# One POOL operation per quantisation, intermediates in PSUM and another order in a two-layer conditioned transformer kernel

## The chip, the cores and the metric

The kernel runs on the 8 cores of one Trainium2 chip. Each core takes 2 of the 16 sequences and holds all weights; the cores don't exchange anything. The metric is the device time of the slowest core in microseconds. Before the change the median of 3 runs is 189.05 us (188.75 to 189.33).

## The reference

Two layers on x of 16 x 256 x 256 (batch, positions, features), conditioned on a side input t and on c, each 16 x 256. The first layer (L0) is fp32: `cond = concat(t, c) @ Wc + bc` gives six modulation vectors; `x = x + a1 * softmax(QK^T / 16) V` with modulated layer norm ahead of it, then `x = x + a2 * gelu(gelu(h @ W1 + b1) @ W2 + b2)` with a hidden width of 1024.

The second layer (L1) is made of bitlinear products:

```
xn = x * rsqrt(mean(x^2) + 1e-8) * nw
s  = 127 / max(max|xn|, 1e-5);  xq = clip(round(xn * s), -128, 127) / s
y  = xq @ ternary(w).T          # ternary(w) = clip(round(w / mean|w|), -1, 1) * mean|w|
```

It first makes six modulation rows from c alone, by five such products with a gated unit and an RMS norm between them (called ada0 to ada5 in the kernel; the last, wa4, is 1536 x 1536). Then, for each sequence: `mx = layernorm(x) * (1 + sc) + sh`; `i, f, g = bitlinear(mx)` with three weights; `f = sigmoid(f)`, `i = silu(i) * (1 - f)`; the scan `o_t = f_t o_(t-1) + i_t` over the 256 positions; `o = rmsnorm(o) * silu(g)`; `x = x + gate * bitlinear(o)`; then `my` from a second modulated layer norm, `u = silu(gate) * value` from a 256 x 2048 product, and `x = x + gate * bitlinear(u)` with K = 1024.

## The kernel before

**Tiling.** A core's two sequences are batches 0 and 1 for L0 (256 positions each, all stages on 128 partitions). For L1 they become four units of 128 positions each: units 0 and 1 are the halves of sequence 0, 2 and 3 of sequence 1. In an entry such as `am_m:3` the number behind the colon is the batch or the unit. Every unit has two PSUM banks (UNIT_BANKS), "bank 0" and "bank 1" of the unit. Buffers of units alternate by parity, so unit 2 uses unit 0's.

**Order.** There is no loop. ORDER is one list, written out, of 587 entries; each of the five engines walks it and issues only the entries that are its own (run_pipeline, L87), in that order. Every dependence is a semaphore wait within the entry. So an engine that waits in one entry holds up all entries of its own that follow. SyncE (SP) issues all DMAs in the same way.

**Weights.** For each ternary weight: sum of absolute values (`abs_*`, ScalarE or VectorE), a product with ones for the sum over partitions (`sum*`, TensorE), `mean*`, a scaled copy that rounds to integers (`round_*`, on VectorE, ScalarE or POOL), and clamping (`tern_*`, `t0` to `t11` for wa4, VectorE). The last ada product (`ada5_mm0`, `ada5_mm1`) needs all of it; `ada5_y0` scales its first half, `spread00` and `spread01` (L1733) copy the rows onto all partitions by products with an identity, and `rows00` and `rows01` move them from PSUM to SBUF. mx_a of a sequence needs its rows.

**The steps of one unit in L1**, each with its engine: `ln3_moments` (VectorE), `ln3_rstd` (POOL, L547 and L549), `mx_a` and `mx_b` (VectorE, L916 and L923), `sq_a` (ScalarE, sum of squares, L783), `z_i z_f z_g` (POOL, times the norm's weights), `am_*` (VectorE, maximum of absolute values, L932), `a_rstd` (POOL), `scales_ifg` (VectorE), `round_*` (ScalarE), `qT_*` (TensorE, transposes), `int_*` (to bf16 integers), `yi yf yg` (TensorE, L1405), `si th sg` (ScalarE, silu, tanh, silu with the dequantisation scale dq, L802), `forget` (VectorE, L1050), `fT_mm ipT_mm` (TensorE, L1400), `fT`, `scan` (VectorE, L1062), `ob`, `sq_so`, `so_rstd`, `vv` (L1071). Then the quantisation o and `yo`, `gate_o`, `x4`; `ln4_*`, `my_a my_b`; the quantisation m; `gates0 val0 gates1 val1` (TensorE, 512 columns each, L1594), `silu0 silu1` (ScalarE), `u0 u1` (VectorE, L1109); the quantisation u (1024 wide), `y_mm`, `gate_u`, `x5` (POOL, L656), `store`.

**A quantisation** (kinds a for i, f and g together, o, m, u) has its scalars in columns of the dictionary QN. ScalarE makes the sum of squares ss; POOL's q_rstd makes ve = ss + eps (L591), r = ve^-0.5 (L593) and fl = ve * r (L599), for kind a also rw = r times the weights' means (L598); VectorE's `scales` makes dx = max(am / 127, fl) (L943), the dequantisation scale dq (L948, L951) and then the quantisation scale qs = 1 / dx (L952), for which ScalarE's round_* (L825, L833) waits.

**Banks.** yi goes to bank 1, yf to bank 0, yg to bank 1 once si has read it; fT to bank 0, ipT to bank 1 once sg has read it.

## Time and profile before

| | |
|---|---|
| median of 3 runs | 189.05 us |
| the profiled execution's own time | 187.86 us |
| its span, core 2 (first to last instruction) | 186.1 us |
| spans of the 8 cores | 180.9 to 186.1 us |
| busy in the span: TensorE, VectorE, ScalarE, POOL | 135.6, 123.9, 109.8, 94.1 us |
| loaded from HBM | 26.4 MB |

The profile is of one execution, told for its slowest core. PE is TensorE's products, PEld its weight loads, DVE VectorE, ACT ScalarE, POOL GpSimd, SP SyncE. PEclk is the granted TensorE clock, 1.00 being 2.4 GHz and 0.50 being 1.2 GHz. L numbers are lines of the kernel. A square bracket behind an instruction is its engine's idle time before it and what ended it. The page's line of slices shows the loads filling the DMA engines for about the first half of the span, and TensorE fullest between 60 and 110 us.

### The profile page before, as it was taken

The numbers are of one execution on the slowest core, as the hardware profiler recorded it, in microseconds if no ns is written. First come the engines' busy times: TensorE is split into PE (matmuls) and PEld (weight loads), VectorE is DVE, ScalarE is ACT, GpSimd is POOL, SyncE is SP. The second block draws the span as 40 slices with busy tenths as digits, with TensorE's granted clock in tenths as the row PEclk, the third lists the DMA queues.
The fourth block names the chain that finished last, engine by engine and source line by source line (L and its number), as shares of the span: only waits on it lengthen the run. The fifth ranks groups of instructions, "written<-read, shape, count | busy, mean of one in ns | idle before, by whom it ended". The sixth has DMA issues, their size and how long they took to land. (4 is left out here: it accounts for less than half of the span.)

```text
span 186.1 us, 2669 instructions; the slowest of 8 cores (180.9 to 186.1 us)
## 1 busy us (share of the span) xinstructions
PE 135.6 (73%) x777; PEld 89.5 (48%) x779; DVE 123.9 (67%) x355; ACT 109.8 (59%) x207; POOL 94.1 (51%) x177
## 2 busy tenths in 40 slices
PE   0159799877889999897798998675678646375552
...
DMA packets 5390, 27.09 MB, mean 146 GB/s; under 512 B 640, under 2 KB 1152, under 8 KB 3712
## 3 DMA queue, kind: packets, MB, share of 16 engines
...
q8 instruction: 6, 0.10, 0.2%
...
## 5 line engine op out<-in xcount | busy, mean ns | idle before, releaser
L683 ACT ACTIVATE tern_wm<-arena 128x1536 bf16<-128x1536 f32 (+5 forms) x17 | 25.0, 1470 | 3.7 <-DMA arena<-wm_dram 2.2
L1501 PE MATMUL bank<-arena,w 128*128 128x256 f32 x64 | 18.0, 441 | 1.9 <-ACT arena L720 1.3
L1394 PE MATMUL bank<-identh,arena 128*128 128x128 f16 x72 | 10.2, 273 | 9.9 <-ACT arena L833 9.6
L1646 PE MATMUL bank<-arena,feat 128*2 128x512 f32 (+1 forms) x32 | 13.5, 581 | 4.2 <-DMA arena<-Wc_dram 4.2
L1501 PEld LDWEIGHTS bank<-arena,w 128*128 128x128 f32 x64 | 13.8, 223 | 5.4 <-issue 1.7
L1594 PE MATMUL bank<-tern_wm,arena 128*128 128x512 bf16 x30 | 13.1, 558 | 3.7 <-ACT arena L792 2.3
L1512 PE MATMUL bank<-arena,w 128*128 128x256 f32 x64 | 14.3, 382 | 1.3 <-ACT arena L767 1.3
L1394 PEld LDWEIGHTS bank<-identh,arena 128*128 128x128 f16 x72 | 6.1, 118 | 15.8 <-ACT arena L833 13.3
L1512 PEld LDWEIGHTS bank<-arena,w 128*128 128x128 f32 x64 | 12.0, 190 | 3.0 <-ACT arena L767 0.9
L534 POOL TENSOR_SCALAR ada_ve_b<-ada_ss_b 128x2 f32<-128x2 f32 x6 | 1.1, 191 | 24.0 <-DVE ada_ss_b L1286 24.0
L697 ACT ACTIVATE cond_rows<-bank 2x512 f32<-2x512 f32 (+1 forms) x4 | 1.7, 472 | 18.2 <-PE bank L1646 18.2
L561 POOL TENSOR_TENSOR ln_ve<-ln_mv,eps_ln 128x2 f32<-128x2 f32 x4 | 1.0, 249 | 21.7 <-DVE ln_mv L901 21.7
L609 POOL TENSOR_TENSOR arena<-arena 128x512 f32<-128x512 f32 x2 | 3.2, 1622 | 16.4 <-DVE arena L1185 16.2
L1192 DVE TENSOR_REDUCE absum<-arena 128x1 f32<-128x1536 f32 (+1 forms) x5 | 10.8, 2166 | 0.0
L690 ACT ACTIVATE arena<-arena,winv 128x1536 int16<-128x1536 f32 (+1 forms) x6 | 10.5, 1784 | 0.3 <-DVE winv L1211 0.3
L1433 PE MATMUL bank<-arena 128*128 128x256 f32 x32 | 9.7, 454 | 0.7 <-ACT arena L756 0.7
L1646 PEld LDWEIGHTS bank<-arena,feat 128*2 128x2 f32 x32 | 2.8, 92 | 14.1 <-issue 12.6
L783 ACT ACTIVATE arena<-arena 128x256 bf16<-128x256 f32 (+1 forms) x12 | 7.5, 625 | 3.3 <-DVE arena L923 1.7
L618 POOL TENSOR_TENSOR arena<-arena,rows 128x256 f32<-128x256 f32 x12 | 9.0, 766 | 0.5 <-DVE arena L923 0.5
L1405 PE MATMUL bank<-tern_wm,arena 128*128 128x256 bf16 x32 | 5.8, 343 | 4.3 <-DVE arena L1041 2.4
L1227 DVE TENSOR_SCALAR arena<-arena,winv 128x1536 int16<-128x1536 f32 (+3 forms) x8 | 8.7, 1096 | 0.1
L1400 PE MATMUL bank<-ident,arena 128*128 128x128 f32 x24 | 6.2, 361 | 3.3 <-DVE arena L1062 1.7
...
## 6 DMA issues: line engine op xcount, KB each, us to landing
...
```

The source lines that it names most:

```text
L618: gp.tensor_tensor(z3[j][b.p], mx[b.p], nrow[("ni", "nf", "ng")[j]], ALU.mult).then_inc(s["z3_ready"], 1)
L683: sc.activation(weight_junk[:, 2 * H * C - size:2 * H * C], x, ACT.Abs, accum_out=absum[:, j:j + 1]).then_inc(s["absum_act"], 1)
L690: sc.activation(out, place, ACT.Copy, scale=winv[:, j:j + 1]).then_inc(s["rounded_act"], 1)
L783: sc.activation(junk[k][b.p], src(b), ACT.Square, scale=scale, accum_out=ss[:, column_of(b)]).then_inc(s[ready], 1)
L1192: ve.tensor_reduce(absum[:, j:j + 1], summand(n), AX.X, ALU.add, apply_absolute_value=True).then_inc(s["absum_dve"], 1)
L1227: ve.tensor_scalar(out, place, winv[:, j:j + 1], None, ALU.mult).then_inc(s["rounded_dve"], 1)
L1394: last = te.transpose(unit_bank(b, which).bitcast(f16)[:, a * P:(a + 1) * P], zh[:, (first + a) * P:(first + a + 1) * P, 0], identh[:, :])
L1433: last = te.matmul(bank[bk_][:, j * D:(j + 1) * D], xT[:, k, j * P:(j + 1) * P], w[:, k, :], start=k == 0, stop=k == K - 1)
L1501: last = te.matmul(bank[3 - q % 2][:, m * S:(m + 1) * S], w1[:, k, (2 * q + m) * P:(2 * q + m + 1) * P], h2T[:, k, :], start=k == 0, stop= ...
L1512: last = te.matmul(bank[3][:, c * S:(c + 1) * S], w2[:, k, c * P:(c + 1) * P], g[:, k, :], start=k == 0, stop=k == HC - 1)
L1594: last = te.matmul(unit_bank(b, which), qTm[b.p][:, k * P:(k + 1) * P], tern["wm1"][:, k, col:col + 512], start=k == 0, stop=k == C - 1)
L1646: last = te.matmul(bank[bk_][0:NB, 0:hi - lo], tcT[:, k * NB:(k + 1) * NB], wc[:, k, 3 * D * h + lo:3 * D * h + hi], start=k == 0, stop=k ...
```

## The change

Five edits that come together:

1. q_rstd on POOL is one operation, the power. eps enters as one more column of the tile of which the squares are summed (mx, vv, my and u get a tail column, written by a VectorE memset in units 0 and 1 alone). VectorE's scales make the reciprocal of the root themselves; dx is a tensor_scalar with the reciprocal as scalar operand; qs comes before dq, and the consumers wait for the second or the third step accordingly. Constants are rescaled (STEP in place of FLOOR), and the columns of a unit lie side by side.
2. The first modulation step (mx_a, my_a) writes to PSUM (`shifted`), mx_b and my_b read it there.
3. si writes silu(i) to the upper half of the unit's bank 1 (`upper`), forget reads it there.
4. yg goes to bank 0 once fT has been read (wait for fT_ready in place of si_ready), sg reads bank 0; ipT_mm no longer waits for sg, ob does.
5. ORDER is another permutation of the same entries; spread10 waits for mx_b of units 0 and 1.

```diff
+
+        def upper(b):
+            return unit_bank(b, 1)[:, D:2 * D]
+
+        SHIFTED_AT = ((5, D), (1, D), (3, 0), (3, D))
+
+        def shifted(b, k):
+            if k == 4:
+                return upper(b)
+            bk_, at = SHIFTED_AT[b.i]
+            return bank[bk_][:, at:at + D]
...
-            def q_rstd(b, k, eps):
+            def q_rstd(b, k):
...
-                gp.tensor_tensor(q["ve"][:, col], q["ss"][:, col], eps[:, 0:1], ALU.add).then_inc(ready, 1)
-                wait(pool, ready, b, 1, 3)
-                gp.tensor_tensor(q["r"][:, col], q["ve"][:, col], neg_half[:, 0:1], ALU.pow).then_inc(ready, 1)
...
-                if k == "a":
-                    if b.i == 0:
-                        pool.wait_ge(s["wmean_ifg_ready"], 1)
-                    gp.tensor_tensor(q["rw"][:, :, b.p], q["r"][:, col].broadcast_to([P, 3]), wmean_ifg[:, :], ALU.mult)
-                gp.tensor_tensor(q["fl"][:, col], q["ve"][:, col], q["r"][:, col], ALU.mult).then_inc(ready, 1)
+                gp.tensor_tensor(q["r"][:, col], q["ss"][:, col], neg_half[:, 0:1], ALU.pow).then_inc(ready, 1)
...
+                    x = src(b)
+                    sc.activation(junk[k][b.p][:, 0:x.shape[-1]], x, ACT.Square, scale=scale,
...
+                    sc.activation(upper(b) if out is None else out[b.p], unit_bank(b, which)[:, 0:D], func,
+                                  scale=QN["a"]["dq"][:, b.p, j:j + 1]).then_inc(s[ready], 1)
...
+                "sq_a": sum_squares("a", lambda b: mx_and_tail[b.p][:, 0:D + 1], "mx_ready", 2, 2, QN["a"]["ss"], "qa_ss", "qa_r"),
...
-                "si": activated("yi_mm", si, 0, 1, ACT.Silu, "si_ready", "ip_ready"),
+                "si": activated("yi_mm", None, 0, 1, ACT.Silu, "si_ready"),
                 "th": activated("yf_mm", th, 1, 0, ACT.Tanh, "th_ready", "ip_ready", "fT_mm"),
-                "sg": activated("yg_mm", sg, 2, 1, ACT.Silu, "sg_ready", "sgg_ready"),
+                "sg": activated("yg_mm", sg, 2, 0, ACT.Silu, "sg_ready", "sgg_ready"),
...
+            def tail_written(b, x, width):
+
+                if b.i < 2:
+                    n = {"D": D, "H": H}[width]
+                    ve.memset(x[b.p][:, n:n + 1], TAIL_VALUE[width])
+
+            def modulated_a(b, k, src, rows, ready):
 
                 wait(dve, s[f"ln{k}_moments"], b, 2, 2)
-                ve.scalar_tensor_tensor(out=out[b.p], in0=src, scalar=LN[k][1][:, b.p, 0:1], in1=rows[:, 1, :],
+                ve.scalar_tensor_tensor(out=shifted(b, k), in0=src, scalar=LN[k][1][:, b.p, 0:1], in1=rows[:, 1, :],
...
-                ve.scalar_tensor_tensor(out=out[b.p], in0=out[b.p], scalar=LN[k][3][:, column_of(b)], in1=rows[:, 0, :],
+                ve.scalar_tensor_tensor(out=out[b.p], in0=shifted(b, k), scalar=LN[k][3][:, column_of(b)], in1=rows[:, 0, :],
...
                 q, steps_, p = QN[k], s[f"q{k}_steps"], b.p
+                root, floor = q["r"][:, p:p + 1], q["floor"][:, p:p + 1]
+                wait(dve, s[f"q{k}_r"], b)
+                ve.reciprocal(floor, root).then_inc(s[f"q{k}_floor"], 1)
...
-                wait(dve, s[f"q{k}_r"], b, 3, 3)
-                ve.scalar_tensor_tensor(out=q["dx"][:, :, p], in0=q["am"][:, :, p], scalar=1.0 / 127.0,
-                                        in1=q["fl"][:, p:p + 1].broadcast_to([P, J]),
-                                        op0=ALU.mult, op1=ALU.max).then_inc(steps_, 1)
+                wait(dve, s[f"q{k}_floor"], b)
+                dx, qs, dq = (q[n][:, p, :] for n in ("dx", "qs", "dq"))
+                ve.tensor_scalar(dx, q["am"][:, p, :], floor, 1.0 / 127.0, ALU.max, ALU.mult).then_inc(steps_, 1)
                 wait(dve, steps_, b, 1, 3)
+                ve.reciprocal(qs, dx).then_inc(steps_, 1)
                 if J == 1:
-                    ve.scalar_tensor_tensor(out=q["dq"][:, :, p], in0=q["dx"][:, :, p], scalar=step, in1=q["r"][:, p:p + 1],
+                    ve.tensor_scalar(dq, dx, root, step, ALU.mult, ALU.mult).then_inc(steps_, 1)
+                else:
+                    if b.i == 0:
+                        dve.wait_ge(s["wmean_ifg_ready"], 1)
+                    ve.scalar_tensor_tensor(out=dq, in0=dx, scalar=root, in1=wmean_ifg[:, :],
                                             op0=ALU.mult, op1=ALU.mult).then_inc(steps_, 1)
-                else:
-                    ve.tensor_tensor(q["dq"][:, :, p], q["dx"][:, :, p], q["rw"][:, :, p], ALU.mult).then_inc(steps_, 1)
-                ve.reciprocal(q["qs"][:, :, p], q["dx"][:, :, p]).then_inc(steps_, 1)
...
-                ve.scalar_tensor_tensor(out=ip[b.p], in0=th[b.p], scalar=1.0, in1=si[b.p], op0=ALU.subtract,
+                ve.scalar_tensor_tensor(out=ip[b.p], in0=th[b.p], scalar=1.0, in1=upper(b), op0=ALU.subtract,
...
-                ve.scalar_tensor_tensor(out=out[b.p], in0=unit_bank(b, 0)[:, 0:D], scalar=QN[k]["dq"][:, 0, column_of(b)],
+                wait(dve, s[f"q{k}_steps"], b, 3, 3)
...
             def yg(b):
                 ternary_made(b, "wg")
                 wait(pe, s["qTg_ready"], b)
-                wait(pe, s["si_ready"], b)
-                unit_product(b, 1, qT3[2], tern["wg"], C, s["yg_mm"])
+                wait(pe, s["fT_ready"], b)
+                unit_product(b, 0, qT3[2], tern["wg"], C, s["yg_mm"])
...
             def ipT_mm(b):
                 wait(pe, s["ip_ready"], b)
-                wait(pe, s["sg_ready"], b)
                 turned_unit(b, 1, ip, s["ipT_mm"])
 
             def ob(b):
                 wait(pe, s["oT_ready"], b)
+                wait(pe, s["sg_ready"], b)
                 turned_unit(b, 0, oT, s["ob_mm"])
 
...
+                    if h == 1 and b == 0:
+
+                        pe.wait_ge(s["mx_ready"], 2 * T)
...
```

Of the order, the pieces with which the prediction deals, by engine:

```
SP      before  qkv cond1 x:1 bcv g1 p0 p4 p1 p5 w1 p2 p3 w2 g2 g3 rows
        after   qkv bcv x:1 g1 cond1 p0 p1 w1 p4 p5 p2 p3 w2 g2 rows g3
TensorE before  k_mm:0 sum0 q_mm:0 ada0_mm cond_mm1 v1_mm:0 ada1_T ada1_B s_mm:0 ada1_mm cond_T1 v0_mm:0 sum1
        after   sum0 q_mm:0 ada0_mm v1_mm:0 ada1_T k_mm:0 v0_mm:0 ada1_B s_mm:0 ada1_mm sum1 cond_mm1
TensorE before  xn2T:1 up0:1 up1:1 spread00 up2:1 up3:1 sum3 down0:1 down1:1 spread01 qT_i:0
        after   xn2T:1 spread00 up0:1 up1:1 up2:1 up3:1 spread01 down0:1 down1:1 qT_i:0
VectorE before  gate2:0 x3:0 ln3_moments:0 mean2 ada5_y0 ln3_moments:1 t6 tern_wg round_r9 mx_a:0
        after   gate2:0 ada5_y0 x3:0 ln3_moments:0 mean2 ln3_moments:1 round_r7 mx_a:0
VectorE before  gate2:1 int_f:0 x3:1 tern_wi ln3_moments:2 scales_ifg:1 ... int_f:1 forget:0 mx_a:3 scan:0 round_wm1
        after   scales_ifg:1 tern_wo tern_wi tern_wg int_f:0 mean3 gate2:1 round_wm1 x3:1 output_steps ln3_moments:2 forget:0
VectorE before  my_b:3 u0:2 am_m:3 u1:2 quant_m:3 z_u:2 am_u:2 quant_u:2 u0:3
        after   my_b:3 am_m:3 quant_m:3 u0:2 u1:2 z_u:2 u0:3 am_u:2 u1:3 quant_u:2
TensorE before  gates1:2 val1:2 qTm_mm:3 gates0:3
        after   gates1:2 qTm_mm:3 val1:2 gates0:3
POOL    before  ln2_rstd:1 ln2_norm:1 round_r6 round_wo round_wf round_wg round_r11 ln3_rstd:0
        after   round_r6 ln2_rstd:1 ln2_norm:1 round_r11 ln3_rstd:0
```

## Rows read from the trace of the kernel before

**Rows 1.** Spans and mean granted clock of the cores.
```profile
core 0: 181.0 us, clock 0.824
core 2: 186.1 us, clock 0.794
```
**Rows 2.** Busy time by stretch, core 2: stretch, length, busy by engine (instructions), clock, DMA, GB/s.
```profile
60.00:111.00 51.00, 46.02 (x297) 38.74 (x295) 38.96 (x98) 40.59 (x68) 31.72 (x36) 0.93 0.48 163
111.00:155.00 44.00, 29.27 (x222) 17.67 (x222) 39.26 (x109) 33.60 (x84) 34.96 (x70) 0.75 0.00 1
155.00:186.00 31.00, 16.48 (x71) 7.02 (x72) 15.93 (x43) 12.33 (x23) 13.00 (x26) 0.56 0.05 17
```
**Rows 3.** The same view, 40 to 60 us, of core 2, then of core 0.
```profile
40.00:60.00 20.00, 17.42 (x89) 13.18 (x86) 12.21 (x52) 12.00 (x19) 4.38 (x12) 0.57 1.00 337
40.00:60.00 20.00, 16.64 (x108) 12.96 (x107) 14.78 (x58) 15.89 (x25) 5.29 (x14) 0.83 0.99 339
```
**Rows 4.** Scalar steps: shortest, median, longest ns; first and last start. Then two timeline rows.
```profile
L943 DVE SCALAR_TENSOR_TENSOR qa_dx<-qa_am,qa_fl x4: 148/351/618, 106.7 to 131.0; 128x3 f32<-128x3 f32 x4
L952 DVE RECIPROCAL qa_qs<-qa_dx x4: 164/166/170, 107.4 to 131.7; 128x3 f32<-128x3 f32 x4
L943 DVE SCALAR_TENSOR_TENSOR qo_dx<-qo_am,qo_fl x4: 152/187/577, 127.0 to 154.9; 128x1 f32<-128x1 f32 x4
L943 DVE SCALAR_TENSOR_TENSOR qm_dx<-qm_am,qm_fl x4: 148/159/709, 136.3 to 167.6; 128x1 f32<-128x1 f32 x4
L948 DVE SCALAR_TENSOR_TENSOR qm_dq<-qm_dx,wstep,qm_r x4: 219/398/647, 137.0 to 167.7; 128x1 f32<-128x1 f32 x4
130.86 0.72 POOL L639 TENSOR_TENSOR arena<-arena 128x256 f32<-128x256 f32 x1
131.05 0.55 DVE L943 SCALAR_TENSOR_TENSOR qa_dx<-qa_am,qa_fl 128x3 f32<-128x3 f32 x1
```
**Rows 5.** Timeline, core 2: start, us, instruction; the quantisation m of unit 2.
```profile
158.91 0.19 POOL L591 TENSOR_TENSOR qm_ve<-qm_ss,eps_D 128x1 f32<-128x1 f32 x1
158.99 0.42 DVE L932 TENSOR_REDUCE qm_am<-arena 128x1 f32<-128x256 f32 x1 [0.45 <-POOL arena L644]
159.18 0.55 POOL L593 TENSOR_TENSOR qm_r<-qm_ve,neg_half 128x1 f32<-128x1 f32 x1
159.81 0.19 POOL L599 TENSOR_TENSOR qm_fl<-qm_ve,qm_r 128x1 f32<-128x1 f32 x1
160.84 0.15 DVE L952 RECIPROCAL qm_qs<-qm_dx 128x1 f32<-128x1 f32 x1
```
**Rows 6.** Timeline: the quantisation u of unit 3.
```profile
175.74 1.21 DVE L932 TENSOR_REDUCE qu_am<-arena 128x1 f32<-128x1024 f32 x1
177.58 0.15 DVE L952 RECIPROCAL qu_qs<-qu_dx 128x1 f32<-128x1 f32 x1
```
**Rows 7.** Groups of instructions: shapes, count, busy us, mean ns, idle before.
```profile
L1071 DVE SCALAR_TENSOR_TENSOR arena<-bank,so_r,arena 128x256 f32<-128x256 f32 x4 | 1.9, 478 | 0.2 <-POOL so_r L549 0.2
L916 DVE SCALAR_TENSOR_TENSOR arena<-arena,ln_mv 128x256 f32<-128x256 f32 x8 | 3.8, 479 | 0.2
L802 ACT ACTIVATE arena<-bank,qa_dq 128x256 f32<-128x256 f32 x12 | 5.5, 466 | 3.3 <-PE bank L1405 3.3
```
**Rows 8.** Timeline: up0:1, tern_wg and spread00.
```profile
89.38 6.77 PE L1501 MATMUL bank<-arena,w 128*128 128x256 f32 x16 [1.11 <-ACT arena L720]
95.04 4.25 DVE L1235 TENSOR_SCALAR tern_wg<-tern_wg 128x512 bf16<-128x512 int16 x1 [2.99 <-POOL tern_wg L583]
95.99 1.50 PE L1733 MATMUL bank<-ident,ada_rows 128*128 128x128 f32 x12
```
**Rows 9.** Timeline: the scales of m of unit 3, behind u1:2 on VectorE.
```profile
165.20 0.41 DVE L932 TENSOR_REDUCE qm_am<-arena 128x1 f32<-128x256 f32 x1
166.88 0.75 DVE L1109 SCALAR_TENSOR_TENSOR arena<-bank,qm_dq,arena 128x512 f32<-128x512 f32 x1 [1.28 <-PE bank L1594]
167.55 0.15 DVE L943 SCALAR_TENSOR_TENSOR qm_dx<-qm_am,qm_fl 128x1 f32<-128x1 f32 x1
```

More of the change, by code:

```diff
@@ new lines @@
+abs_a4 g0:0 g1:0 ada5_T up1:0 row_sums:1 ada5_s ada5_r ada5_B probT:1 abs_a6 ada5_q up2:0 abs_a7 g2:0 round_r0 sum4 up3:0
+av_mm:1 mean4 round_r1 g3:0 round_r4 round_r2 abs_wi round_r3 down0:0 t0 x2:1 round_r6 ln2_rstd:1 load_g3 round_r5 abs_wf
+down1:0 t1 round_r8 abs_wg t2 t3 t4 t5 ln2_moments:1 ada5_mm0 gelu2:0 abs_wo h2T:1 gate2:0 ln2_norm:1 ada5_y0 back:0 sum2
+round_r11 x3:0 ln3_moments:0 xn2T:1 spread00 up0:1 mean2 ln3_moments:1 round_r7 rows00 ln3_rstd:0 mx_a:0 round_r10 g0:1 t6
+ln3_rstd:1 weight_steps mx_b:0 up1:1 negated_gn z_i:0 mx_a:1 sq_a:0 up2:1 z_f:0 mx_b:1 t7 a_rstd:0 sq_a:1 g1:1 abs_wm2 g2:1 t8
@@ L258, in build_program @@
         used[1] = AW23
-        x4, my, zm = (by_parity(D) for _ in range(3))
-        junk = {k: by_parity(D, bf16) for k in ("so", "o")}
+        x4, zm = (by_parity(D) for _ in range(2))
+        my_and_tail = by_parity(D + TAIL)
+        junk = {k: by_parity(D + TAIL, bf16) for k in ("so", "o")}
         used[1] = PAIRS * O6
```

158 lines of the change are left out of this document (79 added, 79 removed).

## The prediction

> **What bounds the kernel now.** I read the spans of the cores first. The slowest, core 2, spans 186.1 us and core 0 only 181.0, at mean clocks of 0.794 and 0.824 [rows 1]. Then the busy time by stretch on core 2 [rows 2]. From 60 to 111 us TensorE is busy 46.0 of 51 us at clock 0.93, while VectorE works 39.0: the fp32 products of the first layer set the end there, and the ternary layer's units 0 and 1 are being quantised beside them. From 111 to 155 us, TensorE falls to 29.3 of 44 and VectorE is busy 39.3 of 44 (89%): a VectorE-bound stretch in which four units overlap. From 155 to 186 nobody is above 53%: a chain of latencies, units 2 and 3 through the MLP. So an edit pays in full in the last stretch if it lies on the chain, about by VectorE's share in the middle one, and hardly at all before 111 us unless it moves TensorE. The difference between cores arises early: from 40 to 60 us core 2 had a granted clock of 0.57 and core 0 0.83, for nearly the same TensorE work [rows 3]. Neither the chain of waits nor any group of instructions at the end explains the 5 us between these cores.
>
> **One POOL operation per quantisation.** There are 16 quantisations (four kinds, four units). Before, POOL adds eps, takes the power -0.5 and multiplies back: for m of unit 2 that runs from 158.91 to 160.00 [rows 5], 1.09 us; only the power is left, 0.55 us. eps now comes in as a 257th (1025th) column of the summed tile, which costs ScalarE one element and VectorE eight small memsets. In exchange VectorE makes a reciprocal of its own (164 to 170 ns by the nearest row, qa_qs in [rows 4]), and the reciprocal that ScalarE waits for is made before the dequantisation scale instead of after it. For m of unit 2: the root could end at 158.91 + 0.55 = 159.46, the maximum ends at 158.99 + 0.42 = 159.41 [rows 5]; reciprocal, dx and qs in line, at some 0.2 us each from start to start, end at about 160.1 against 160.84 + 0.15 = 160.99. That is -0.9 us, the largest case (POOL late, one step stretched). The smallest is u of unit 3: there the maximum ends at 175.74 + 1.21 = 176.95 and qs is done at 177.73 [rows 6]; from 176.95 dx and qs in line end at about 177.4, -0.35. I take -0.9, -0.35 and -0.35 for the three quantisations (m, then o and u by the small case) that the last units pass behind one another: **-1.6 us in the tail**, bounds -0.8 and -2.7.
>
> **Steps that waited for POOL.** The small steps of the scales show stretches: qa_dx up to 618 ns where its minimum is 148 (twice: +0.47 and, as the median of 351 tells, +0.40), qo_dx +0.43, qm_dx +0.56, qm_dq +0.43 and (median 398) +0.36, while the reciprocal with a single input never leaves 164 to 170 [rows 4]. Each stretched one ends with a POOL operation that ran when it started, as qa_dx at 131.05 + 0.55 with POOL's 130.86 + 0.72 [rows 4]. Between 111 and 155 us that is 0.47 + 0.40 + 0.43 + 0.56 + 0.43 = 2.3 us of VectorE. The change gives dx a column as scalar instead of a second tensor; only the a-kind dq keeps two tensors. Against it stand nine more reciprocals in that stretch, 9 x 0.2 = 1.8 us. So VectorE gains only 0.5 us there; the shorter POOL chain and qs ahead of dq give latency at three places of a unit's path, about 0.35 each, so -1.0. The Trainium skill (SBUF — State Buffer, "Who interferes with whom") says that a VectorE instruction with two SBUF inputs and a GpSimd instruction that reads SBUF exclude one another, whoever is first; the trace agrees, with 618 against 148 ns. The same page would also give a gain for mx_b and forget, whose first input now lies in PSUM; I count none, because the sum must stand on rows.
>
> **PSUM places.** mx_a writes its result to PSUM, mx_b reads it there; ScalarE writes silu(i) there and forget reads it. Reading: a scalar_tensor_tensor of 256 columns takes 478 ns with an input in PSUM and 479 with all in SBUF [rows 7]: 0. A write of VectorE into PSUM isn't in the trace; by that same pair I take 0, with bounds of -0.1 and +0.1 us an operation, eight operations, -0.8 to +0.8. The rule that speaks against the change is in the Trainium skill (VectorE: DVE Perf Modes, the section on the TRN2 errata): a fixed 120 cycles for a PSUM source against 58 for an SBUF one. The rows show 1 ns the other way, so the measurement decides; an estimate by the page, eight operations of 62 cycles at 0.96 GHz, would be +0.5 us.
>
> **g in bank 0.** The g product now waits until fT has left bank 0, and ob waits for sg. In return ipT no longer waits for sg, whose activation takes 0.47 us [rows 7], so the scan can start sooner. Behind the g product in TensorE's queue stand ipT and products of the neighbour unit; behind ob's wait the neighbour's transposes. Product, activation and two hand-overs make about 1.2 us, the scan behind ipT covers most of it. Bounds: -0.5 a unit (the wait for sg goes) and +0.6 (all of it bare beyond the scan). I take +0.3 on the two units on the path, with the memsets and the extra semaphores **+0.8 in all**.
>
> **The order, before 111 us.** spread00 (1.50 us of TensorE) goes from behind up1:1 to ahead of up0:1, where TensorE idles 1.11 us for h2T [rows 8]. But VectorE now makes ada5_y0 before x3:0, which xn2T:1 waits for, and POOL's round_r6 stands ahead of ln2_norm:1. I take -1.1 + 0.6 = **-0.5**. The load of the second half of Wc goes behind the wa2/wa3 loads, cond_mm1 behind sum1; p4 and p5 wait for it. p0, p1 and w1 queue ahead of them, so the DMA engines stay fed. cond_mm1 covered the wait for ada1; v0_mm and k_mm now do. I count 0, bounds -1.5 and +2.5.
>
> **The order, from 89 to 155 us.** rows00 exists some 6 us earlier, so mx_a:0, the maxima and both scales of units 0 and 1 run before TensorE is free. VectorE's tern_wg, which took 4.25 us at 95.04 beside a rounding of POOL [rows 8], goes behind the scales. That costs nothing now, since TensorE is the bound, and the new place doesn't matter either; what it brings is that scales_ifg:1, tern_wi and unit 1's roundings leave the stretch from 111 on, some 0.8 us of VectorE and one wait of the unit-1 chain. Against it round_wm1 now stands ahead of x3:1 and forget:0. Net **-0.8**; bounds -3 and +2. With the 0.5 and 1.0 above, the middle stretch gives -2.3.
>
> **The order in the tail.** Unit 3's maximum is done at 165.20 + 0.41 = 165.61, yet its scales start at 167.55 because u1:2, waiting for its product until 166.88, is ahead in VectorE's queue [rows 9]. The new order has quant_m:3 ahead of u0:2. That is up to -1.9 us for unit 3, at the price of u0:2 and thus val1:2 being later by up to 1. I take **-1.0**, bounds 0 and -1.9.
>
> **Sum**: -0.5 - 2.3 - 1.6 - 1.0 + 0.8 = -4.6 us. The profiled execution took 187.86 us (a span of 186.1 and 1.8 around it), 1.2 under the median of the runs shown; from 187.86 it would be 183.3, from the median of 189.05 it is 184.5.
>
> **Rivals.** (a) *The gain stays in other waits.* Sixteen POOL steps fewer, but the order decides who is behind whom: if in the VectorE-bound stretch only the net 0.5 us is paid and the tail is set by the maxima (-0.35 three times), with +0.8 for g, the rest is -0.8: 188.3. For it: VectorE's sum hardly changes. Against it: the 1.94 us of unit 3's idle quantisation is in plain sight. (b) *Slower: the low-clock stretch of TensorE grows.* Between 28 and 57 us the new order takes away cond_mm1 as filler in front of ada1 and puts it behind sum1, which waits for ScalarE's sums over wa2 and wa3. In the trace, cores whose clock fell to half for longer between 40 and 60 us (mean 0.57 against 0.83) are 5.1 us later at the end [rows 1, 3]. If every core idles there and runs at half clock for as long again as core 2 did, another 5 us come, and with -2.6 of gains left on the rest that is +2.4: 191.5. It decides from about 5 us more of TensorE at half clock than core 2 has. Against it: loads of wa2 and wa3 come earlier by the 1.5 MB that moved behind. (c) *The same mechanism the other way*: no core has the long low stretch, so all finish like core 0, and with half of the gains the kernel comes to about 180.5. (d) *The change doesn't do what it says*: the steps of the scales are stretched as before, since something else than the second tensor makes them wait: the 2.3 us come back, 186.8; this lies within the forecast's range.
>
> **Chances.** Forecast (182 to 187.5) 0.56; (a) 0.15; (b) or another in-order wait of that size 0.19; (c) 0.10. Within 0.3% (about 0.6 us, what a measurement of this kernel can tell from no change) falls a third of (a), 0.05; slower is (b), 0.19; faster the rest, 0.76. The range for 8 in 10 is 180.8 to 189.8, which takes in (a), most of (c) and a small part of (b).
>
> **What would show it.** After: POOL has one operation per quantisation, 36 operations fewer (16 times eps and product, four times rw); no dx above 0.2 us; mx_a:0 near 92 us and unit 1's scales done before 111; TensorE's last down product no later than 110; ob:0 not waiting over 0.3 us for sg; qTm_mm:3 no longer idle for u1:2. I am wrong if the 111 to 155 us stretch keeps its 44 us in spite of this, if VectorE writes to PSUM take over 0.6 us, or if the clock from 40 to 60 us is under 0.57 on most cores.

## The result and the profile after

After the change the kernel takes 180.3 us (median of 4 runs, 179.5 to 180.6), before it 189.2 us (188.8 to 190.1) on the same chip: a ratio of 0.952, 95% interval 0.947 to 0.957. A second comparison (after_again, below) gave 0.955 (0.948 to 0.962). The forecast was 184.5 us with a range from 180.8: the direction is right, the gain of 8.9 us is nearly twice the 4.6 that was forecast, and it lies just outside the range. Some executions are in a slower state, in which some cores show a lower granted clock: all ratios leave them out, but the traces of after_again, g_si_back, old_early and psum_back, used below, are of such executions.

The page of the changed kernel, head and busy times:

```profile
span 178.3 us, 2670 instructions; the slowest of 8 cores (174.8 to 178.3 us)
PE 126.8 (71%) x777; PEld 86.5 (49%) x779; DVE 123.1 (69%) x379; ACT 108.0 (61%) x206; POOL 85.2 (48%) x139
```

The same stretches as in [rows 2], now on core 4, the slowest:

```profile
60.00:111.00 51.00, 45.25 (x298) 38.33 (x296) 39.51 (x107) 39.81 (x70) 28.22 (x29) 0.93 0.49 170
111.00:155.00 44.00, 28.14 (x217) 17.43 (x214) 39.80 (x133) 33.55 (x82) 33.12 (x53) 0.82 0.01 4
155.00:178.00 23.00, 11.60 (x51) 5.21 (x52) 12.71 (x33) 10.54 (x18) 7.87 (x11) 0.65 0.05 17
```

Fixed stretches hide the gain, as VectorE (third busy figure) is still at 90% from 111 to 155 us; only more gets done in it. So I cut at events that both kernels have: the end of x3:1 (first layer done for unit 1), the end of x4:0, the end of x4:2, the end of x5:3 (last result). Before, core 2, by these cuts:

```profile
113.28:131.58 18.30, 13.01 (x138) 9.59 (x138) 16.31 (x46) 13.07 (x36) 14.41 (x31) 0.76 0.00 1
131.58:155.93 24.35, 15.58 (x80) 7.87 (x80) 21.59 (x63) 18.88 (x44) 20.64 (x41) 0.71 0.00 1
155.93:183.89 27.96, 15.72 (x66) 6.25 (x65) 15.57 (x40) 11.73 (x22) 12.22 (x24) 0.56 0.04 15
```

After, core 4:

```profile
112.66:127.40 14.74, 10.02 (x61) 7.00 (x60) 13.54 (x52) 12.81 (x34) 13.39 (x23) 0.80 0.01 2
127.40:150.53 23.13, 13.78 (x81) 7.29 (x80) 21.30 (x69) 17.77 (x43) 16.83 (x26) 0.90 0.00 1
150.53:176.00 25.47, 14.28 (x65) 6.70 (x64) 16.01 (x44) 11.87 (x22) 10.76 (x17) 0.62 0.04 16
```

x3:1 ends at nearly the same time (113.28 and 112.66), and behind it 42.65 us become 37.87 up to x4:2, and 27.96 become 25.47 in the tail. In the middle VectorE was idle for 4.75 of 42.65 us (16.31 + 21.59 busy); now it is idle for 3.0 of 37.87, and it is busy 3.1 us less. Over all eight cores the medians are: x3:1 at 110.7 before and 110.0 after; x3:1 to x4:2 42.7 and 38.3; x4:2 to x5:3 27.8 and 25.7. Below, **middle** and **tail** mean these two medians for each kernel. They leave out what happens before x3:1, where kernels with the same instructions differ by up to 2 us.

But x3:1 is not a neutral mark. It reads what `back:1`, TensorE's last transposes of the first layer, has made, and the new order has the 2.35 us of round_wm1 ahead of it in VectorE's queue. Before, core 2 (back:1, x3:1), then after, core 4 (round_wm1, back:1, x3:1):

```profile
111.90 0.65 PE L1413 MATMUL bank<-ident,arena 128*128 128x128 f32 x4 [0.22 <-DVE arena L1009]
112.59 0.69 DVE L1015 TENSOR_TENSOR arena<-bank,arena 128x512 f32<-128x512 f32 x1 [0.56 <-PE bank L1413]
```

```profile
109.72 2.35 DVE L1255 TENSOR_SCALAR tern_wm<-arena,winv 128x4096 int16<-128x4096 f32 x1
110.02 0.61 PE L1441 MATMUL bank<-ident,arena 128*128 128x128 f32 x4
111.98 0.68 DVE L1036 TENSOR_TENSOR arena<-bank,arena 128x512 f32<-128x512 f32 x1
```

On the medians x3:1 ends 0.7 us behind back:1 before and 2.0 after. From the end of back:1 to the last result 71.3 us become 66.1. So of the 7.1 us that the last result comes earlier (medians 181.3 and 174.2), 5.2 lie behind the first layer and 1.9 ahead of it; counted by x3:1 it is 6.4 and 0.7. The 1.9 (back:1 at 110.0 and 108.1) is not sure to be the change's: in after_ipT_late, old_tail and qs_last, which have after's order up to there, back:1 ends at 110.1 to 110.3. The last column of the table counts from back:1.

### The profile page after: what moved, and what is told of

Same layout as the page of the kernel before. It is cut to its first block, busy times and chain, and to the rows that moved or that the text cites. A ratio compares the mean times of both kernels' runs of the same rounds, so it can differ in the third digit from the quotient of the medians.

```text
span 178.3 us, 2670 instructions; the slowest of 8 cores (174.8 to 178.3 us)
## 1 busy us (share of the span) xinstructions
PE 126.8 (71%) x777; PEld 86.5 (49%) x779; DVE 123.1 (69%) x379; ACT 108.0 (61%) x206; POOL 85.2 (48%) x139
## 4 chain that ended last, share of the span: by engine, by line
DMA 24%; PE 24%; DVE 20%; issue 15%; POOL 8%; ACT 4%; SPq 2%; POOLq 1%; DVEq 0%; ACTq 0%
DMA arena<-wa_dram 24%; PE bank L1540 9%; PE bank L1454 3%; PE bank L1674 3%; PE bank L1529 2%; PE bank L1461 2%; DVE arena L1255 2%; POOL arena L659 1%; DVE qu_am L949 1%; DVE ln_st L919 1%; POOL arena L647 1%; POOL arena L664 1%; POOL arena L652 1%; DVE tern_wm L1263 1%; POOL ln_rstd L565 1%
## 5 line engine op out<-in xcount | busy, mean ns | idle before, releaser
L1674 PE MATMUL bank<-arena,feat 128*2 128x512 f32 (+1 forms) x32 | 12.7, 556 | 6.6 <-DMA arena<-Wc_dram 6.6
L1529 PE MATMUL bank<-arena,w 128*128 128x256 f32 x64 | 15.3, 385 | 1.1 <-ACT arena L775 1.0
L1540 PE MATMUL bank<-arena,w 128*128 128x256 f32 x64 | 15.8, 410 | 0.0
L1255 DVE TENSOR_SCALAR arena<-arena,winv 128x1536 int16<-128x1536 f32 (+3 forms) x8 | 12.7, 1584 | 2.1 <-ACT arena L698 2.0
L1540 PEld LDWEIGHTS bank<-arena,w 128*128 128x128 f32 x64 | 13.1, 206 | 2.2
L1622 PE MATMUL bank<-tern_wm,arena 128*128 128x512 bf16 x30 | 10.3, 458 | 5.0 <-ACT arena L801 1.8
L1529 PEld LDWEIGHTS bank<-arena,w 128*128 128x128 f32 x64 | 11.6, 190 | 3.3 <-issue 1.9
L599 POOL TENSOR_SCALAR arena<-arena,winv 128x1536 int16<-128x1536 f32 x2 | 8.3, 4164 | 8.6 <-DVE arena L1255 8.6
L801 ACT ACTIVATE arena<-bank 128x256 bf16<-128x256 f16 (+1 forms) x16 | 6.8, 433 | 5.0 <-PE bank L1422 5.0
L728 ACT ACTIVATE arena<-bank,mod_shift,mod_scale 128x256 f32<-128x256 f32 x8 | 4.1, 558 | 7.8 <-PE bank L1441 4.8
L1441 PE MATMUL bank<-ident,arena 128*128 128x128 f32 x32 | 5.6, 302 | 4.1 <-POOL arena L590 1.9
L907 DVE BATCH_NORM_STATS2 ln_st<-arena 128x6 f32<-128x256 f32 x8 | 3.0, 415 | 8.0 <-DMA arena<-x_dram 8.0
```

The costliest lines, as they stand in the source:

```text
L599: gp.tensor_scalar(out, place, winv[:, j:j + 1], None, ALU.mult).then_inc(s["rounded_pool"], 1)
L801: sc.activation(out[b.p][:, 0:size], unit_bank(b, which).bitcast(f16)[:, 0:size], ACT.Copy, bias=-BIAS16).then_inc(s[ready], 1)
L1255: ve.tensor_scalar(out, place, winv[:, j:j + 1], None, ALU.mult).then_inc(s["rounded_dve"], 1)
L1529: last = te.matmul(bank[3 - q % 2][:, m * S:(m + 1) * S], w1[:, k, (2 * q + m) * P:(2 * q + m + 1) * P], h2T[:, k, :], start=k == 0, stop= ...
L1540: last = te.matmul(bank[3][:, c * S:(c + 1) * S], w2[:, k, c * P:(c + 1) * P], g[:, k, :], start=k == 0, stop=k == HC - 1)
L1622: last = te.matmul(unit_bank(b, which), qTm[b.p][:, k * P:(k + 1) * P], tern["wm1"][:, k, col:col + 512], start=k == 0, stop=k == C - 1)
```

## The experiments

Each kernel was compared with the kernel before on its own chip; the other columns come from one trace of each kernel, so small differences say little: after and after_again are the same kernel and differ by 0.5 us in the sum, and the cores of one trace differ by 0.3 to 2.5.

| kernel | ratio to before (95%) | middle | tail | sum | from back:1 |
|---|---|---|---|---|---|
| before | 1 | 42.7 | 27.8 | 70.6 | 71.3 |
| after | 0.952 (0.947 to 0.957) | 38.3 | 25.7 | 64.1 | 66.1 |
| after_again | 0.955 (0.948 to 0.962) | 38.5 | 26.0 | 64.6 | 66.5 |
| new_steps_old_order | 0.999 (0.996 to 1.001) | 43.1 | 27.6 | 70.6 | 71.3 |
| old_code_new_order | 1.004 (1.001 to 1.006) | 44.1 | 26.8 | 71.2 | 73.1 |
| new_steps_new_order | 0.987 (0.984 to 0.990) | 41.7 | 25.7 | 67.4 | 69.3 |
| g_si_back | 0.976 (0.968 to 0.983) | 42.8 | 25.5 | 68.3 | 70.3 |
| g_sg_first | 0.993 (0.988 to 0.997) | 42.4 | 26.3 | 68.8 | 70.6 |
| after_ipT_late | 0.977 (0.971 to 0.984) | 40.5 | 25.7 | 66.4 | 68.3 |
| steps_back | 188.3 us against 190.2, without an interval | 41.4 | 27.2 | 68.6 | 70.6 |
| pool_chain | 0.994 (0.990 to 0.997) | 41.7 | 27.3 | 69.0 | 70.8 |
| two_tensors | 0.969 (0.964 to 0.975) | 38.6 | 26.2 | 64.8 | 66.8 |
| qs_last | 0.975 (0.968 to 0.983) | 38.9 | 26.2 | 65.0 | 66.9 |
| psum_back | 0.971 (0.966 to 0.976) | 38.5 | 26.0 | 64.5 | 66.6 |
| si_back | 0.961 (0.952 to 0.971) | 38.8 | 25.6 | 64.3 | 66.4 |
| old_early | 0.984 (0.979 to 0.989) | 38.6 | 25.8 | 64.3 | 66.4 |
| old_hand | 0.985 (0.980 to 0.989) | 38.9 | 26.3 | 65.1 | 68.5 |
| old_mid | 1.013 (1.010 to 1.017) | 46.8 | 26.3 | 73.0 | 75.0 |
| old_tail | 0.975 (0.972 to 0.979) | 38.2 | 27.5 | 65.7 | 67.6 |
| x3_first | 0.979 (0.974 to 0.985) | 40.5 | 26.0 | 66.5 | 67.2 |

(The sum is the median of the cores' own sums, so it can differ from the two columns by some tenths.)

Ratio and sum do not always agree. qs_last, two_tensors and psum_back come within 1 us of after in the sum, yet their ratios are 0.969 to 0.975, which is 3 to 4 us more than after's; of the rest 1 to 2 us lie ahead of x3:1 (at 111.1 to 112.2, in after at 110.0). The kernel after was not run in the same comparisons, so whether that rest belongs to the kernels or to the chips is open. The prices below are read from the sums, and hold for what lies behind x3:1 alone.

### Which part brings the time: each alone

The new steps (one POOL operation, extra column, VectorE's reciprocal) put into the kernel before; the new order put into the kernel before; both together without g in bank 0 and without PSUM places. In the new order with g in bank 1 three places had to move:

```
 g in bank 1, new order:
- ... yg:1 sq_so:0 ... sg:1 ...          + ... yg:1 sg:1 sq_so:0 ...
- ipT_mm:2 ... sg:2     ipT_mm:3 ... sg:3  + sg:2 ipT_mm:2 ... sg:3 ipT_mm:3
```

> The kernel before with one part of the change alone: one POOL operation per quantisation (extra column, reciprocal on VectorE, qs ahead of dq). Order as before, g in bank 1, silu(i) and the modulation steps in SBUF. Before is 189.2 and after 180.3 us on the runs so far. Theory F (the split that the forecast used): this part gives its own terms, -1.6 in the tail and -1.5 in the middle, so about 186.1. Theory O (the gain is the order's): the old order keeps the shortened steps behind the same instructions, 187.5 or more. Theory I (steps and order only pay together): 188.5 to 189.

> The kernel before with the new order alone. Since the g product is still in bank 1 here, ipT waits for sg; so ipT of units 2 and 3 stands behind sg of the same unit, and sg of unit 1 directly behind its g product. Theory F: the order's terms of the forecast, -0.5 -0.8 -1.0, so about 186.9. Theory O: the order alone brings 6 of the 8.9 us, about 183. Theory I: 188 or more.

> Both parts, new steps and new order (with the same repair for ipT and sg), but g in bank 1 and everything in SBUF as before. The difference from the kernel after is the PSUM places and the bank of g. Theory F: g in bank 0 costs +0.8, PSUM places 0, so this kernel is 0.8 faster than after, about 179.5. Theory G (the bank of g is where the missing gain comes from, since the scan no longer waits for sg): 182 to 183.

Neither alone gains anything: sums of 70.6 and 71.2 against 70.6, and from back:1 the new order alone even loses 1.8 us (73.1 against 71.3). Together they bring 3.2 us (2.0 from back:1, and 2.5 by the ratio), and the places of g, silu(i) and the modulation steps another 3 (67.4 becomes 64.1, or 64.6 in after_again). So the parts don't add up; theory I was right, and the forecast's sum of independent terms was wrong in kind. What became of POOL's saved time in the old order is to be seen in its trace, core 1, POOL:

```profile
122.26 0.19 POOL L577 TENSOR_TENSOR so_ve<-so_ss,eps_o 128x1 f32<-128x1 f32 x1 [2.25 <-ACT arena L806]
...
126.25 0.55 POOL L621 TENSOR_TENSOR qo_r<-qo_ss,neg_half 128x1 f32<-128x1 f32 x1 [0.54 <-ACT arena L806]
...
130.62 0.74 POOL L661 TENSOR_TENSOR arena<-arena 128x256 f32<-128x256 f32 x1 [0.47 <-DVE arena L1117]
```

POOL's busy time behind x3:1 falls from 47.3 to 41.2 us, but from 113 to 185 us it now waits 9.6 us for ScalarE, where it waited 6.3, and 22.4 for VectorE, where it waited 15.2 (before on core 2): the old order keeps those inputs as late as they were.

### g in bank 0: the position of ipT

g_si_back undoes g in bank 0 (and silu(i) in PSUM, which can't lie in the bank that the g product writes) with the repair above. g_sg_first undoes the same with the other repair. after_ipT_late leaves the code of after alone and takes only the repaired order.

```
 g_si_back, g_sg_first: yg
-                wait(pe, s["fT_ready"], b)
-                unit_product(b, 0, qT3[2], ...)
+                wait(pe, s["si_ready"], b)
+                unit_product(b, 1, qT3[2], ...)
 ipT_mm
+                wait(pe, s["sg_ready"], b)
 g_sg_first, order: + yg:2 sg:2 ipT_mm:2, + sg:3 ipT_mm:3
```

> The kernel after with g in bank 1 and silu(i) in SBUF again (silu(i) cannot share the bank with the g product); ipT waits for sg again, so ipT of units 2 and 3 stands behind sg of its unit and sg of unit 1 directly behind its g product. mx_a and my_a stay in PSUM, the steps of the scales stay new. Theory F: g in bank 0 cost +0.8, so this is 0.8 faster than after. Theory G (ipT and the scans freed from sg are the missing gain): 3 to 4 us slower than after, with x3:1 to x4:2 at 41 to 42 us instead of 38.3 and scan:3 5 us later.

> The kernel after, its code unchanged (g in bank 0), but in the order that g in bank 1 had needed: ipT of units 2 and 3 behind sg of its unit, sg of unit 1 directly behind its g product. With g and silu(i) back as well, x3:1 to x5:3 took 68.3 us against 64.1 to 64.6 for after. Theory P (the gain of bank 0 is the position: ipT and the scans of units 2 and 3 ahead of their g product and activation): this order alone loses 3 us or more, x3:1 to x5:3 at 67 us or more. Theory W (it is the wait itself): within 1 us of after.

> g in bank 1 and silu(i) in SBUF, as in g_si_back, but with the other repair of the order: silu(g) of each unit moved up ahead of its ipT instead of ipT behind it (g product and activation of units 1, 2 and 3 directly ahead of their ipT). Theory P: the activation (0.47 us) and the g product now stand on the way to the scan, but the scans keep their place: 1 to 2 us slower than after, x3:1 to x5:3 at 65.5 to 66.5 us. Theory W: as slow as g_si_back, 68 us.

g in bank 1 costs 4 us or so, with either repair (68.3 and 68.8). The repaired order alone costs 2 (66.4), between what theory P asked for (67 or more) and theory W (within 1 us of after). The remaining 2 us belong to the wait itself or to the work on the way to the scan; which, was not separated. g_sg_first was expected at 65.5 to 66.5 and missed by over 2 us. A second pair gives less: psum_back and new_steps_new_order, both with the modulation steps in SBUF, differ by g, silu(i) and the repair, and lie 2.9 us apart (64.5 and 67.4). So g is worth 3 to 4 us.

In after, TensorE, core 4, turns ip of unit 2 ahead of that unit's g product (line L1428: two of the four at 132.00, the other two are unit 3's f; the products at 132.89 and 133.62 are g of units 2 and 3). For unit 3 ip is turned behind the g product, at 135.25, but ahead of ScalarE's silu(g), at 135.80. With g in bank 1 both must stand behind silu(g):

```profile
131.57 0.63 PE L1433 MATMUL bank<-tern_wi,arena 128*128 128x256 bf16 x2
132.00 1.06 PE L1428 MATMUL bank<-ident,arena 128*128 128x128 f32 x4
132.89 0.38 PE L1433 MATMUL bank<-tern_wg,arena 128*128 128x256 bf16 x2
133.25 0.29 PE L1422 MATMUL bank<-identh,arena 128*128 128x128 f16 x2
133.62 0.38 PE L1433 MATMUL bank<-tern_wg,arena 128*128 128x256 bf16 x2
135.25 0.44 PE L1428 MATMUL bank<-ident,arena 128*128 128x128 f32 x2
135.80 0.47 ACT L812 ACTIVATE arena<-bank,qa_dq 128x256 f32<-128x256 f32 x1
```

The scans of units 2 and 3 end at 135.8 and 137.6; before, on core 2, they ended at 140.4 and 148.5. Not all of this is g's: counted from back:1 the scan of unit 3 ends at 36.0 before, 32.9 with the new order alone, 30.4 with the new steps too, 31.9 in g_si_back and 27.0 in after (medians).

### The new steps: which of their parts

steps_back takes the old arithmetic with everything else as after. pool_chain leaves VectorE as after and gives POOL its three operations back. two_tensors gives dx and dq their second tensor back. qs_last moves the reciprocal behind dq.

```
 pool_chain
-  tensor_tensor(r, ss, neg_half, pow)
+  tensor_tensor(ve, ss, zero, add); tensor_tensor(r, ve, neg_half, pow); tensor_tensor(fl, ve, r, mult)
 two_tensors
-  tensor_scalar(dx, am, floor, 1/127, max, mult)
+  scalar_tensor_tensor(dx, in0=am, scalar=floor, in1=per127, max, mult)
 qs_last
-  dx, qs, dq      + dx, dq, qs
```

> The kernel after with the arithmetic of the scales as before: POOL adds eps, takes the power and multiplies back, dx with two tensors, qs last; no extra column and no reciprocal of the floor. Order, g in bank 0 and the PSUM places are after's. Theory F: -1.6 in the tail and -1.5 in the middle are given back, after + 3.1. Theory O (the order hides them): after + 1. On the old order the same steps alone brought 0.2 us.

> The kernel after, but POOL does three operations in a row per quantisation again (add zero, power, product with a result that nobody uses) and VectorE waits for the third. VectorE's steps stay as after. All old steps together gave x3:1 to x5:3 68.6 us. Theory L (POOL's latency in every quantisation, 0.55 us more each, is the gain): 67 us or more. Theory V (it is VectorE's stretched two-tensor steps): 65.5 or less.

> The kernel after, but dx and dq of every quantisation read two tensors from SBUF again (dx with a tile of 1/127 in place of the constant, dq with the root as tensor); POOL stays with one operation. Theory V (such a step is stretched by 0.4 us when POOL works beside it): stretches of 0.55 to 0.7 us on qx_dx and qx_dq appear, and x3:1 to x5:3 rises by 1 to 2 us. Theory L: the stretches are rare, since POOL has less to do, and the rise is under 0.5 us.

> The kernel after, but the reciprocal that ScalarE's rounding waits for is made behind dq again, as before the change, so every rounding starts about 0.1 to 0.2 us later. Forecast: part of the 0.35 us a quantisation, over the four or five that a late unit passes behind one another 0.5 to 0.9 us in x3:1 to x5:3 (64.1 to 64.6 for after). Rival: hidden, under 0.3 us.

Undoing the steps costs 4 to 4.5 us (68.6), and POOL's chain alone costs all of it (69.0). This is what theory L expected. POOL in after, core 4:

```profile
118.58 0.55 POOL L607 TENSOR_TENSOR qa_r<-qa_ss,neg_half 128x1 f32<-128x1 f32 x1
119.09 1.42 POOL L626 TENSOR_TENSOR arena<-arena,rows 128x256 f32<-128x256 f32 x2
120.46 0.73 POOL L642 TENSOR_TENSOR arena<-arena,rows 128x256 f32<-128x256 f32 x1
121.15 0.55 POOL L607 TENSOR_TENSOR qo_r<-qo_ss,neg_half 128x1 f32<-128x1 f32 x1
121.67 0.72 POOL L634 TENSOR_TENSOR arena<-arena,rows 128x256 f32<-128x256 f32 x1
```

and in pool_chain, core 6, the same work:

```profile
119.11 0.19 POOL L607 TENSOR_TENSOR qa_ve<-qa_ss,eps_zero 128x1 f32<-128x1 f32 x1
119.39 0.55 POOL L609 TENSOR_TENSOR qa_r<-qa_ve,neg_half 128x1 f32<-128x1 f32 x1
120.01 0.19 POOL L611 TENSOR_TENSOR qa_fl<-qa_ve,qa_r 128x1 f32<-128x1 f32 x1
120.16 1.41 POOL L630 TENSOR_TENSOR arena<-arena,rows 128x256 f32<-128x256 f32 x2
121.53 0.73 POOL L646 TENSOR_TENSOR arena<-arena,rows 128x256 f32<-128x256 f32 x1
122.21 0.19 POOL L607 TENSOR_TENSOR qo_ve<-qo_ss,eps_zero 128x1 f32<-128x1 f32 x1
```

No row has an idle time: in after POOL has no gap over 0.15 us from 115.3 to 127.4 us, and every quantisation takes 0.54 us more of it in pool_chain (from 118.58 to 119.09 there, from 119.11 to 120.16 here, 0.51 against 1.05). Four roots of quantisations stand between x3:1 and x4:0 (a of units 2 and 3, o of units 0 and 1), and that stretch grows from 14.7 to 16.8 us: 4 x 0.54 = 2.2. Where POOL's queue is full, its instructions count in full, small ones too. The windows of pool_chain, core 6, by the same cuts (compare with after's above) show what VectorE pays: in the first of them its idle time doubles from 1.2 to 2.5 us, while POOL is busy for 91 and 88%:

```profile
113.19:130.02 16.83, 10.51 (x68) 7.19 (x64) 14.33 (x52) 13.24 (x34) 14.83 (x31) 0.71 0.01 2
130.02:155.05 25.03, 16.32 (x79) 8.26 (x80) 21.90 (x69) 18.08 (x42) 17.97 (x38) 0.67 0.00 1
```

two_tensors brings the stretched steps back: on its core 1

```profile
L966 DVE SCALAR_TENSOR_TENSOR qo_dx<-qo_am,qo_floor,per x4: 219/338/768, 121.3 to 150.0; 128x1 f32<-128x1 f32 x4
...
L966 DVE SCALAR_TENSOR_TENSOR qm_dx<-qm_am,qm_floor,per x4: 219/220/773, 131.8 to 160.3; 128x1 f32<-128x1 f32 x4
```

against these in after, core 4:

```profile
L964 DVE TENSOR_SCALAR qo_dx<-qo_am,qo_floor x4: 214/214/216, 122.0 to 149.8; 128x1 f32<-128x1 f32 x4
...
L964 DVE TENSOR_SCALAR qm_dx<-qm_am,qm_floor x4: 212/214/215, 132.2 to 159.6; 128x1 f32<-128x1 f32 x4
```

Stretches of the scales' steps (time above the shortest of a kind, counting those over 0.08 us) add up to 2.0 us of VectorE behind 112 us there, 0.35 in after and 2.65 in before. The 1.7 us cost only 0.2 to 0.7 us of the sum. So the second tensor that the forecast named does bring most of the stretches back, and its price was too high. qs_last costs 0.4 to 0.9; 0.5 to 0.9 was expected, but this hardly stands out from the 0.5 between the two traces of after.

### The places in PSUM

psum_back: `return {3: mx, 4: my}[k][b.p]` for every k. si_back: silu(i) in its SBUF tile.

> The kernel after with the first modulation step (mx_a, my_a) written to SBUF again; silu(i) and g stay as after. Theory F: 0, so 180.3. Rival S (an instruction with two SBUF inputs excludes POOL's reads, so the eight second steps were stretched or stretched POOL): 0.5 to 1 us slower, about 181.

> The kernel after with silu(i) written to SBUF again and forget reading it there (g stays in bank 0). si then also waits until forget of two units before is done. Theory F: 0 (the same 0.45 to 0.47 us to either place). Rival S (two SBUF inputs of forget against POOL): +0.3 to +0.6 for the stretched forgets.

In the sum 64.5 and 64.3 against 64.1 to 64.6: nothing, as forecast. The ratios (0.971 and 0.961) allow more, but what they have more lies ahead of x3:1. One pair does not fit: g_si_back and new_steps_new_order differ by the place of the modulation steps alone, and PSUM costs 0.9 us in the sum there (68.3 and 67.4), while their ratios (0.976 and 0.987) say the opposite. That stayed open. VectorE's write to PSUM, in after:

```profile
L933 DVE SCALAR_TENSOR_TENSOR bank<-arena,ln_mv x8: 470/488/1055, 92.6 to 156.5; 128x256 f32<-128x256 f32 x8
```

488 ns against 479 with all in SBUF [rows 7], and one stretched case of 1.06 us.

### The order, section by section

Each kernel is after with the parts of one section in their old relative order: listed ahead of x2:1, from there to x3:1, from there to x4:2, and the rest. For old_mid, fT, yg and sg had to stand behind fT_mm of their unit. x3_first is one edit of the section ahead of x3:1.

```
 old_tail, VectorE
- quant_m:3 u0:2 u1:2     + u0:2 am_m:3 u1:2 quant_m:3
 old_tail, TensorE
- qTm_mm:3 val1:2         + val1:2 qTm_mm:3
 x3_first, VectorE
- round_wm1 x3:1          + x3:1 round_wm1
```

> The kernel after, but the parts that the new order lists ahead of x2:1 (the first 77 us: loads, first layer up to the attention output of unit 1) in their old relative order among themselves. Theory E (the early order, with the place of cond_mm1 and of the loads, brought a faster TensorE clock from 28 to 60 us): 2 to 3 us slower than after, about 182.5, with the granted clock of 40 to 60 us back at 0.6 to 0.7 on the slowest core. Theory F: 0 (180.3).

> The kernel after, but the parts between x2:1 and x3:1 (77 to 112 us: end of the first layer, quantisation of units 0 and 1 of the ternary layer) in their old relative order. Theory F: -0.5 and -0.8 are given back, 181.6. Theory H (early quantisation: the ternary layer starts with its inputs ready, and this is worth all of the 3.3 us from x3:1 to the first scan): 183.5 or more.

> The kernel after, but the parts between x3:1 and x4:2 (112 to 150 us) in their old relative order; fT, yg and sg of a unit stand directly behind its fT_mm, which bank 0 for g demands. Theory F: this order was worth nothing but the place of round_wm1, 0 to +0.5, about 180.6. Theory M (interleaving of units 2 and 3, scan:3 11 us earlier, was worth what is missing): 183 to 184.

> The kernel after, but the parts from x4:2 on in their old relative order (u1:2 ahead of quant_m:3, val1:2 ahead of qTm_mm:3). Theory F: the forecast's tail term of 1.0 is given back, 181.3 (bounds 180.3 to 182.2).

> The kernel after, but x3:1 stands ahead of round_wm1 (2.35 us of VectorE) in VectorE's queue instead of behind it. In after, the data of x3:1 are there at 110.6 us and it starts at 111.98, behind round_wm1. Theory B (VectorE is the bound from 111 us on, and round_wm1 only changes places): 0 to 1 us slower than after, since forget:0 and the first scan come up to 2 us later. Theory C (x3:1 feeds units 2 and 3 and is late): 0.5 to 1 us faster, which would beat both kernels.

> The changed kernel once more, as the control beside the kernels of this call. In the earlier runs kernels whose first 112 us are identical to after's took 36.8 us from x2:1 to x3:1 where after took 35.1, with a granted clock of 0.81 instead of 1.00 from 95 us on. If that is a matter of the chip and not of the kernels, after shows it too in some of its runs and its ratio to before lies within 0.95 to 0.965. If the ratio stays at 0.952, the reordered kernels have lost it by themselves.

- old_mid is the worst, 9 us in the sum and slower than before: its middle takes 46.8 us. Part of this is the order that bank 0 forces on a queue not made for it (fT, yg, sg in a block), so 9 us isn't the worth of the new order; the run shows how strongly code and order hang together.
- old_tail loses 1.8 us in the tail (25.7 to 27.5) where 1.0 was forecast.
- old_early loses nothing behind x3:1 (64.3) and 5 us ahead of it, 3 of them ahead of x2:1, which ends at 78.3, against 75.1 in after and 75.0 in before. 2 to 3 us were expected.
- old_hand seems to lose 0.5 to 1 us (65.1), but from back:1 it is 2.0 to 2.4 (68.5): its x3:1 stands behind the scales of unit 1 and round_wm1 and ends 3.6 us behind back:1. The first scan ends 7.0 us behind back:1, against 5.4 in after and 7.4 before, so this section's order is worth most of what the first scan gained from there, though not the 3.3 us of theory H. No kernel with both old sections and the rest new was run, so what the two are worth together isn't known.
- x3_first costs 2 us in the sum (66.5), where 0 to 1 slower or up to 1 faster was expected. Most of this is the mark: x3:1 now ends 0.7 us behind back:1, as before the change, and round_wm1 falls into the sum. From back:1 it is 67.2, 0.7 to 1.1 more than after. Ahead of x3:1 round_wm1 fills time in which VectorE waits for back:1, and the forecast had booked it as a cost. On core 1 of x3_first:

```profile
113.25 0.69 DVE L1048 TENSOR_TENSOR arena<-bank,arena 128x512 f32<-128x512 f32 x1 [1.02 <-PE bank L1453]
113.86 2.34 DVE L1267 TENSOR_SCALAR tern_wm<-arena,winv 128x4096 int16<-128x4096 f32 x1
```

- after_again, run to see whether the kernels of this section lose time ahead of x3:1 by themselves, keeps its ratio (0.955, where 0.95 to 0.965 was to speak for the chip and 0.952 for the kernels). In its trace x2:1 to x3:1 took 35.0 us on two cores and 36.4 to 37.4 on the others; in after 34.8 to 35.2 on all. So the kernel after can show the longer times too, but this one trace does not tell what the other kernels owe to themselves. That stayed open.

## Why the prediction missed

**The sign and the place** were right: most of the gain lies behind x3:1. **Before 111 us** the forecast had -0.5; x3:1 moved by 0.7 (medians 110.7 and 110.0) and back:1 by 1.9. Both are well within the 5 us that the cores of one execution differ by.

**Tail: -2.6 forecast, -2.1 on the medians, -2.5 between the two slowest cores.** The total holds, its split doesn't. m of unit 2 in after, core 4, against [rows 5]:

```profile
153.60 0.55 POOL L607 TENSOR_TENSOR qm_r<-qm_ss,neg_half 128x1 f32<-128x1 f32 x1
153.97 0.41 DVE L949 TENSOR_REDUCE qm_am<-arena 128x1 f32<-128x256 f32 x1
...
154.98 0.21 DVE L964 TENSOR_SCALAR qm_dx<-qm_am,qm_floor 128x1 f32<-128x1 f32 x1
155.22 0.16 DVE L966 RECIPROCAL qm_qs<-qm_dx 128x1 f32<-128x1 f32 x1
```

From the start of the maximum to the end of qs are 1.41 us, before 158.99 to 160.99, 2.00: -0.6, where -0.9 was booked. For u of unit 3, from the end of the maximum to the end of qs, 0.78 us became 0.62 (169.00 to 169.62): -0.16, where -0.35 was booked. The order of m of unit 3 went as forecast: its maximum ends at 159.21, its qs at 160.00, and u1:2, which stood ahead of it [rows 9], runs at 162.29. But the steps without the order bring 0.2 us here (27.8 to 27.6), the order without the steps 1.0 (26.8); taken out of after, the steps cost 1.5 (27.2) and the order 1.8 (27.5). That fits a shortened step paying only where the next instruction in the queue is ready too; it was not tested by itself.

**Middle: the failed step.** Forecast -2.3 with +0.8 for g; measured -4.4 (-3.2 if counted from back:1). Two terms were wrong, and so was adding them up as independent, since steps and order paid only together:

- *g in bank 0, +0.8.* It gives 3 to 4 us (g_si_back, g_sg_first, psum_back). The working priced the hand-overs that g gains and saw only one activation of 0.47 us go; its lower bound was -0.5 a unit. It did not see that without the wait ipT can stand ahead of the g product in unit 2 and ahead of silu(g) in unit 3, which the new order uses and which is worth 2 us (after_ipT_late). In g_si_back, counted from back:1, the scans of units 2 and 3 end 3.6 and 4.9 us later than in after, and x4:2 4.6. Where the other 1 to 2 us come from is open.
- *POOL's shorter chain, -1.0 in the middle.* With g in bank 0 and the new order, old steps cost 3.1 us there (38.3 to 41.4), and pool_chain 3.4. The forecast took "VectorE 39.3 of 44" [rows 2] as the bound and did not ask about POOL with its 35.0 of 44. But POOL's time isn't evenly spread: in after its queue runs without a gap for 12 us where a of units 2 and 3 and o of units 0 and 1 meet, and before, on core 2, it already did so for 10 us, from 123.63 to 133.68.

*VectorE +0.5 and the stretches*: the stretches went as forecast (2.65 to 0.35 us behind 112 us; 2.3 was worked out), but the mark "no dx above 0.2 us" was too sharp: 0.21 is the shortest of them, and one qa_dx, which has no second tensor any more, took 0.58 and ended together with a POOL operation (121.18 and 121.19). The Trainium skill (SBUF — State Buffer, "Who interferes with whom") says that an instruction with two SBUF inputs contends with a GpSimd instruction that reads SBUF; two_tensors agrees, with 768 against 216 ns. What such a stretch costs is another matter: 1.7 us of them cost 0.2 to 0.7. (The forecast calls the PSUM operand of forget its first input; it is the second. Nothing hangs on it.)

**The rivals.** (a), that the gain stays in other waits, is what happens to each part alone (0.999 and 1.004), not to the whole. (b) and (c) named the granted clock from 40 to 60 us. After, core 4, then old_early, core 6:

```profile
40.00:60.00 20.00, 16.04 (x108) 11.46 (x106) 11.26 (x45) 11.77 (x23) 8.53 (x17) 0.91 0.99 334
```

```profile
40.00:60.00 20.00, 17.32 (x89) 12.98 (x88) 11.78 (x50) 12.24 (x18) 4.39 (x12) 0.58 1.00 335
```

Every core of after has 0.83 or 0.91 in this stretch, before had 0.57 to 0.83, and old_early again has 0.57 to 0.83. So the clock rose, the opposite of (b), and (c)'s condition came true. Its time, 180.5, is also nearly the one measured, but by luck: it comes out when counted from 187.86 (from 189.05, as the forecast counts, it is 181.7), and the gain didn't take its path. x2:0 came 3.3 us earlier (50.5 to 47.2), but x2:1 did not (75.0 and 75.1): the early gain was given back by 77 us, with the DMA engines at a share of 0.95 from 60 to 77 us on core 4 (before 0.66 on core 2); what sets x2:1 wasn't tested. Nor does the clock explain the middle: before had 0.70 to 0.77 there and took 42.0 to 43.0 us, core 0 of after had 0.73 and took 38.9. (d) didn't happen.

**The range** failed with its lower end: it rested on independent bounds that were added, and both wrong terms were bounded from single instructions (0.47 us, 0.55 us), not from the queues behind them.
